# Forty blocks instead of forty-six: the two parts of a mixture of experts share a block per expert

### What does this kernel compute?

```python
x = x + 0.5 * moe(layernorm(x), router_w, expert_fc, expert_proj)   # mixture 0
x = x + attention(layernorm(x), Wqk, bqk, Wgate, bgate, Wproj, bproj)  # 16 heads, windows, causal
x = x + 0.5 * moe(layernorm(x), router_w, expert_fc, expert_proj)   # mixture 1

def moe(x, router_w, expert_fc, expert_proj):        # E = 8 experts, 128 -> 512 -> 128
    expert_ids = argmax(softmax(x @ router_w.T))     # one expert per row
    h = square(relu(x @ expert_fc[e]))               # only e = the row's expert counts
    return h @ expert_proj[e].T
```

### What was edited?

The second part of a mixture goes on filling the last block of each expert, which the first part left unfilled. So 32 + 8 = 40 blocks do, 20 pairs. The first part's whole blocks come first, then the 8 shared ones, then whole blocks of the second part. Mixture 0 is now parted into 16 and 16 tiles. Only the whole blocks that are certain to exist can be loaded before the second part is scattered: `CROSS` falls from 9 and 13 pairs to 4 and 6. The first gather waits for 12 pairs of mixture 0 instead of 10. In mixture 1, choice, ranks and counts of the late tiles come before the block loop; their inverse roots and scaling move to GpSimd, and all blocks are put out after the last scatter. The work that `ffn(0, ...)` of VectorE does between blocks, from `NP - 8` on, is written as before.

```diff
-SEG = ((slice(0, 12), slice(12, N_TILES)), (slice(0, 20), slice(20, N_TILES)))
+SEG = ((slice(0, 16), slice(16, N_TILES)), (slice(0, 20), slice(20, N_TILES)))
 SEG_TILES = [[s.stop - s.start for s in segs] for segs in SEG]
-MOST = max(max(n) for n in SEG_TILES)
-NBS = [[n + E - 1 for n in ns] for ns in SEG_TILES]
-BLOCK0 = [(0, n[0]) for n in NBS]
-NB = sum(NBS[0])
+MOST = max(max(n) for n in SEG_TILES) + 1
+
+
+NB = 40
+NBS = [[ns[0] + E, NB] for ns in SEG_TILES]
+FULL = [ns[0] - (E - 1) for ns in SEG_TILES]
 SCALE = HEAD ** -0.5
 EPS = 1e-5
 BIG = 1e30
 NP = NB // 2
-CROSS = [n[0] // 2 for n in NBS]
+CROSS = [n // 2 for n in FULL]
...
-LN1 = (slice(0, 6), slice(6, 12), slice(12, 22), slice(22, N_TILES))
+LN1 = (slice(0, 8), slice(8, 16), slice(16, 24), slice(24, N_TILES))
 LN2 = (slice(0, 12), slice(12, 20), slice(20, N_TILES))
-LN_TILES = max(s.stop - s.start for s in (*LN1, *LN2))
+LN_TILES = max(LN1[1].stop, *(s.stop - s.start for s in (*LN1, *LN2)))
...
-        EARLY_OUT = 6
-
-        LATE = ((0, 8), (8, NBS[1][0]), (NBS[1][0], NB))
+        LATE = ((0, 8), (8, 2 * CROSS[1]), (2 * CROSS[1], NB))
...
-                    pool.wait_ge(st_s[v], 16 * (CROSS[0] + 1 if h == 0 else NP))
+                    pool.wait_ge(st_s[v], 16 * (NBS[0][h] // 2))
                 for t in range(SEG[0][h].start, SEG[0][h].stop):
                     pool.indirect_dma_start(
-                        out=yg[:, t, :], out_offset=None, in_=y_d[0:(BLOCK0[0][h] + NBS[0][h]) * 128, :],
+                        out=yg[:, t, :], out_offset=None, in_=y_d[0:NBS[0][h] * 128, :],
...
-                if 3 <= i < 7:
+                if 3 <= i:
...
-            put_out(range(0, EARLY_OUT))
-            normalise(pool, 1, (rstd_s, len(SEG[0]) + 3), SEG[1][1])
-            scatter(1, 1, SEG[1][1], 8)
-            put_out(range(EARLY_OUT, NB))
+            for i in range(5, B):
+                roots(i + 3, batch(i))
+                normalise(pool, 1, (root_s, i + 3), batch(i))
+            scatter(1, 1, SEG[1][1], 10)
+            put_out(range(NB))
...
-            act.wait_ge(slot_s, 1)
+            act.wait_ge(expert_s, 1)
             act.wait_ge(ffn_w_s, 32)
 
-            ffn(0, {CROSS[0] - 2: [lambda: act.wait_ge(slot_s, 2)]})
+
+            ffn(0, {SEG_TILES[0][0] // 2 - 2: [lambda: act.wait_ge(expert_s, 2)]})
...
-            act.wait_ge(slot_s, 3)
-            ffn(1, {0: [lambda: square_sums(13, batch(B - 2))], 1: [lambda: square_sums(14, batch(B - 1))],
-
-                    CROSS[1] - 2: [lambda: act.wait_ge(slot_s, 4)]},
-                before=[lambda: route_copy(1, 14, (2, 4)), lambda: route_copy(1, 15, (2, 4))])
+            act.wait_ge(expert_s, 3)
+            ffn(1, {
+                    SEG_TILES[1][0] // 2 - 2: [lambda: act.wait_ge(expert_s, 4)]},
+                before=[lambda: route_copy(1, 14, (2, 4)), lambda: route_copy(1, 15, (2, 4)),
+                        lambda: square_sums(14, batch(B - 1))])
...
+                if h:
+                    step(nc.vector.tensor_tensor(n_tok[:, :], n_tok[:, :], left[:, f, :], ALU.add))
+
                 step(nc.vector.tensor_tensor(by_expert(over, k), n_tok[:, :].unsqueeze(2).to_broadcast([128, E, k]),
-                                             const("full_blocks")[:, 0:k].unsqueeze(1).to_broadcast([128, E, k]), ALU.is_gt))
+                                             const("full_blocks")[:, 1:k + 1].unsqueeze(1).to_broadcast([128, E, k]),
+                                             ALU.is_gt if h else ALU.is_ge))
...
+            def bases(f, h):
+
+                k = SEG_TILES[f][h]
+                first = by_expert(before, k)[:, :, 0]
+                if h == 0:
+                    step(nc.vector.tensor_copy(whole[:, f:f + 1], blk_end[:, E - 1:E]))
+                    step(nc.vector.tensor_tensor(shared[:, f, :], const("block_no")[:, 0:E], whole[:, f:f + 1].to_broadcast([128, E]),
+                                                 ALU.add))
+                    step(nc.vector.scalar_tensor_tensor(left[:, f, :], n_blk[:, :], -128.0, n_tok[:, :], ALU.mult, ALU.add))
+                    step(nc.vector.tensor_scalar(limit[:, :], blk_end[:, :], 128.0, None, ALU.mult))
+                    step(nc.vector.tensor_tensor(base[:, :], blk_end[:, :], n_blk[:, :], ALU.subtract))
+                    step(nc.vector.scalar_tensor_tensor(base[:, :], base[:, :], 128.0, first, ALU.mult, ALU.subtract))
+                    step(nc.vector.tensor_tensor(shift[:, :], shared[:, f, :], blk_end[:, :], ALU.subtract))
+                    return
+
+                step(nc.vector.tensor_scalar(limit[:, :], shared[:, f, :], 1.0, 128.0, ALU.add, ALU.mult))
+                step(nc.vector.scalar_tensor_tensor(base[:, :], shared[:, f, :], 128.0, first, ALU.mult, ALU.subtract))
+                step(nc.vector.tensor_tensor(base[:, :], base[:, :], left[:, f, :], ALU.add))
+                step(nc.vector.tensor_tensor(shift[:, :], blk_end[:, :], n_blk[:, :], ALU.subtract))
+                step(nc.vector.tensor_tensor(shift[:, :], shift[:, :], whole[:, f:f + 1].to_broadcast([128, E]), ALU.add))
+                step(nc.vector.scalar_tensor_tensor(shift[:, :], shift[:, :], float(E - 1), shared[:, f, :],
+                                                    ALU.add, ALU.subtract))
+
             def place_blocks(f, h):
 
-                k, blocks, b0 = SEG_TILES[f][h], NBS[f][h], BLOCK0[f][h]
-                step(nc.vector.tensor_tensor(base[:, :], blk_end[:, :], n_blk[:, :], ALU.subtract))
-                step(nc.vector.scalar_tensor_tensor(base[:, :], base[:, :], 128.0, by_expert(before, k)[:, :, 0],
-                                                    ALU.mult, ALU.subtract))
-                step(nc.vector.tensor_tensor(past[:, 0:blocks, :],
-                                             const("block_no")[0:1, 0:blocks].unsqueeze(2).to_broadcast([1, blocks, E]),
-                                             blk_end[0:1, :].unsqueeze(1).to_broadcast([1, blocks, E]), ALU.is_ge))
-                step(nc.vector.tensor_reduce(expert_f[:, 0:blocks], past[:, 0:blocks, :], AX.X, ALU.add))
-                step(nc.vector.tensor_scalar(expert[:, b0:b0 + blocks], expert_f[:, 0:blocks], float(E - 1), None, ALU.min))
+                a, b = (0, SEG_TILES[f][0]) if h == 0 else (SEG_TILES[f][0], NB)
+                blocks = b - a
+                if h == 0:
+                    step(nc.vector.tensor_tensor(past[:, 0:blocks, :],
+                                                 const("block_no")[0:1, 0:blocks].unsqueeze(2).to_broadcast([1, blocks, E]),
+                                                 blk_end[0:1, :].unsqueeze(1).to_broadcast([1, blocks, E]), ALU.is_ge))
+                    step(nc.vector.tensor_reduce(expert_f[:, 0:blocks], past[:, 0:blocks, :], AX.X, ALU.add))
+
+                    step(nc.vector.tensor_tensor(later[:, f, :], const("block_no")[0:1, 0:NB],
+                                                 whole[0:1, f:f + 1].to_broadcast([1, NB]), ALU.subtract))
+                    step(nc.vector.scalar_tensor_tensor(in_shared[:, 0:blocks], later[:, f, 0:blocks], float(-E),
+                                                        past[:, 0:blocks, E - 1], ALU.add, ALU.mult))
+                else:
+                    step(nc.vector.tensor_scalar(limit[0:1, :], blk_end[0:1, :], float(E), None, ALU.add))
+                    step(nc.vector.tensor_tensor(past[:, 0:blocks, :], later[:, f, a:b].unsqueeze(2).to_broadcast([1, blocks, E]),
+                                                 limit[0:1, :].unsqueeze(1).to_broadcast([1, blocks, E]), ALU.is_ge))
+                    step(nc.vector.tensor_reduce(expert_f[:, 0:blocks], past[:, 0:blocks, :], AX.X, ALU.add))
+
+                    step(nc.vector.scalar_tensor_tensor(in_shared[:, 0:blocks], later[:, f, a:b], float(E), later[:, f, a:b],
+                                                        ALU.is_lt, ALU.mult))
+                step(nc.vector.tensor_tensor(expert_f[:, 0:blocks], expert_f[:, 0:blocks], in_shared[:, 0:blocks], ALU.add))
+                nc.vector.tensor_scalar(expert[:, a:b], expert_f[:, 0:blocks], float(E - 1), None,
+                                        ALU.min).then_inc(expert_s, 1)
 
             def place_tokens(f, h, b):
 
                 k = SEG_TILES[f][h]
                 ranks = bank[b][:, 0:k * E].rearrange("p (t e) -> p t e", e=E)
+                each = lambda a: a.unsqueeze(1).to_broadcast([128, k, E])
                 step(nc.vector.tensor_tensor(by_expert(place, k), by_expert(before, k),
                                              base[:, :].unsqueeze(2).to_broadcast([128, E, k]), ALU.add))
                 step(nc.vector.tensor_tensor(slot_e[:, 0:k, :], by_expert(place, k).rearrange("p e t -> p t e"), ranks,
                                              ALU.add))
+
+                step(nc.vector.tensor_tensor(beyond[:, 0:k, :], slot_e[:, 0:k, :], each(limit[:, :]), ALU.is_ge))
```

(63 more changed lines are left out.)

### What did one profiled run look like?

One profiled execution on the slowest core, in us unless ns is written; L12 is line 12 of the kernel. 1 busy time (PEld: TensorE's weight loads), 2 busy tenths in 40 slices (PEclk: granted clock), 3 DMA queues, 4 the chain that ended last, 5 costly groups with the idle time before them and its releaser, 6 DMA issues.

```text
span 480.5 us, 10035 instructions
## 1 busy us (share of the span) xinstructions
PE 399.6 (83%) x2836; PEld 373.4 (78%) x2837; DVE 317.0 (66%) x674; ACT 284.3 (59%) x875; POOL 242.1 (50%) x246
## 2 busy tenths in 40 slices
PE   1941899999987779967999989995946979999990
PEld 1941799999985667957897979794935969999990
DVE  4877245557773797997798696959883584545550
ACT  2321477767746565863789686854513747767750
POOL 4047770071206786771558181715573347777541
PEclk9999999999999876995999898978666889999996
DMA  8981332243213853250527152122124413362210
GB/s 253 409 252 44 94 120 72 74 112 91 66 45 92 178 110 90 58 119 2 136 58 162 29 126 68 23 56 35 67 100 138 130 31 118 106 178 61 73 33 1
DMA packets 85356, 48.17 MB, mean 100 GB/s; under 512 B 45873, under 2 KB 80313, under 8 KB 85072
## 3 DMA queue, kind: packets, MB, share of 16 engines
q1 hardware_dynamic: 80272, 37.32, 29.8%
q0 software_dynamic: 5056, 10.52, 7.1%
HBM read 25.66 MB, written 22.98 MB: 101 GB/s over the span
## 4 chain that ended last, share of the span: by engine, by line
PE 59%; DVE 17%; POOL 9%; issue 6%; DMA 4%; ACT 3%; POOLq 0%; DVEq 0%; SPq 0%
PE bank L1268 17%; PE bank L1259 17%; PE bank L1346 4%; POOL late_rows_d L483 4%; PE bank L1378 4%; POOL rows_d L483 3%; PE bank L1356 3%; PE bank L1250 2%; PE bank L1327 2%; ACT late L696 2%; DVE osh L1018 2%; DVE fcb L1038 2%; PE bank L1234 2%; PE bank L1344 2%; POOL late L502 1%
## 5 line engine op out<-in xcount | busy, mean ns | idle before, releaser
L1268 PE MATMUL bank<-wo,hT 128*128 x736 | 102.3, 283 | 5.2 <-ACT hT L618 5.2
L917 DVE TENSOR_SCALAR hT<-bank 128x512 f32<-128x512 f32 x92 | 63.6, 692 | 61.2 <-PE bank L1259 60.7
L1259 PE MATMUL bank<-xT,fcb 128*128 128x128 f32 x736 | 101.9, 283 | 0.7 <-ACT xT L602 0.7
L1268 PEld LDWEIGHTS bank<-wo,hT 128*128 128x128 f32 x736 | 91.2, 195 | 6.5 <-issue 5.9
L1259 PEld LDWEIGHTS bank<-xT,fcb 128*128 128x128 f32 x736 | 93.7, 199 | 1.5 <-ACT xT L602 1.5
L612 ACT ACTIVATE fcb<-fc 128x512 f32 x92 | 57.7, 629 | 52.7 <-PE bank L1259 52.7
L493 POOL DMA_INDIRECT out_rows<-late x46 | 45.3, 984 | 38.0 <-DVE late L926 27.9
L618 ACT ACTIVATE hT<-hT 128x512 f32<-128x512 f32 x92 | 57.6, 627 | 10.2 <-DVE hT L917 9.9
L696 ACT ACTIVATE late<-bank,nmax 128x128 f32<-128x128 f32 (+1 forms) x128 | 50.2, 396 | 5.1 <-DVE nmax L979 4.6
L1346 PE MATMUL bank<-kT,qT 128*128 128x128 f32 (+4 forms) x256 | 52.5, 337 | 0.0
L706 ACT ACTIVATE PT<-bank 128x384 f32<-128x384 f32 (+1 forms) x56 | 28.7, 513 | 37.1 <-PE bank L1356 37.0
(11 more groups left out here) (133 smaller groups left out, 793.1 us busy)
## 6 DMA issues: line engine op xcount, KB each, us to landing
ks<-k_d SPq DMA_DIRECT2D x32, 192.0 KB, 3.2
late_rows_d<-hT SPq DMA_DIRECT2D x5, 1028.0 KB, 6.9
rows_d<-late SPq DMA_DIRECT2D x2, 1472.0 KB
xs<-rows_d SPq DMA_DIRECT2D x23, 128.0 KB
y_d<-ys SPq DMA_DIRECT2D x46, 64.0 KB
xs<-late_rows_d SPq DMA_DIRECT2D x23, 128.0 KB
late<-late_rows_d SPq DMA_DIRECT2D x2, 1225.5 KB, 6.5
fc<-in_w_fc SPq DMA_DIRECT2D x1, 2048.0 KB, 16.6
```

Of the source, the lines that this page charges most:

```text
L917: nc.vector.tensor_scalar(hT[:, v, :, :].rearrange("p k c -> p (k c)"), bank[v][:, :], 0.0, None, ALU.max).then_inc(r_s, 1)
L1259: mm = pe.matmul(bank[v][:, k * 128:(k + 1) * 128], fcb[:, v, k * 128:(k + 1) * 128], xT[:, v, :], start=True, stop=True)
L1268: mm = pe.matmul(bank[OUT_BANK[f] + v][:, 0:128], hT[:, v, k, :], wo[:, ds(e, 1), k, :], start=(k == 0), stop=(k == KT - 1))
```

### How long did it take before?

| | before |
|---|---|
| median of three runs | 481.65 us |
| profiled execution, its own time | 482.25 us |
| its span | 480.5 us |
| PE busy (TensorE matmul) | 399.6 us, 83% |
| DVE busy (VectorE) | 317.0 us, 66% |
| ACT busy (ScalarE) | 284.3 us, 59% |
| POOL busy (GpSimd) | 242.1 us, 50% |
| second and first products of the experts (L1268, L1259), share of the chain that ended last | 17% and 17% |

### What was predicted before the run?

The prediction took TensorE to bound the block loop in both mixtures, about 4.05 and 3.8 us a pair. It summed 481.65 + 9 (first mixture) - 7 (second) + 1.5 (slower clock) to about 485 us, range 476 to 493.

### Did it help?

New time over old: 1.0461, so slower.

The changed kernel took 503.15 us (median of ten, 497.01 to 508.75), against 481.18 us (median of ten, 475.06 to 485.55) for the kernel before: 22.0 us more, a ratio of 1.0461 with a 95% interval of 1.0397 to 1.0525. Medians and ranges here take in all executions, ratios and intervals only those in the faster of the chip's two states. The profiled execution took 502.12 us and has a span of 500.0 us.

The account below looks back on a forecast made before the run.

Parts of the forecast that it names:

- the largest term: Mixture 0, pair 12: VectorE waits for the first gathered batches and holds its relu back some 14 us, +14.
- The later start: Before mixture 0's loop: sixteen tiles scattered instead of twelve, 5.4 us, plus about 3 us for routing and slot arithmetic, +8.5.
- The earlier crossing: Mixture 0, before pair 4: the loop waits for late scatters, load landing near 79, wanted near 75.5, +3.5.
- a general allowance: Whole kernel: a slower clock after the new idle stretches, +1.5 us.
- Three pairs fewer: Block loops: three pairs saved, worth 12.1 us in mixture 0 and 11.6 in mixture 1 if rows arrive in time.
- After the loop: Behind mixture 0's loop: four gathers instead of eight stand ahead of the next residual, -5 us.
- Mixture 1: Second mixture: wait of some 9 us before pair 6, late load takes back 1, loop ends earlier, -7 us net.

### Why was the prediction wrong?

The forecast was slower, 485 us, with a range of 476 to 493; the changed kernel took 503.15 us. The direction and the mechanisms held, and the sizes did not: it forecast +3.4 us and got +22.0 (+19.5 between the two profiled spans).

**The main cause is the gather of mixture 0, which now starts in the very pair in which VectorE adds the first gathered batch.** The first gather waits for 12 pairs, VectorE's additions begin in pair 12 and stand in front of the relu. VectorE waits 8.86, 3.37 and 3.83 us for the three batches, and the eight pairs from there to the end of the loop take 47.6 us instead of 30.7, +16.9. It is shown twice: in the kernel before, with 46 blocks and only the gather's start moved to the pair of the first addition, the time went from 480.7 to 501.04 us (ratio 1.049, 1.0444 to 1.0537), as much as the whole change costs; in the changed kernel, with only the additions and what follows from them moved three to four pairs later, the loop's end came 16.4 us earlier and the time fell to 491.14 us (ratio to before 1.0296 instead of 1.0461), although the stretch behind the loop, where squares and roots then stood, was 5.9 us longer. The prediction named this as the largest term, at +14; it was 2.9 us too low. The gather is the largest cause and not the only one: without its wait the kernel is still slower than before.

**The later start.** Sixteen tiles are routed and scattered ahead of the loop instead of twelve. The forecast was +8.5, the trace has +10.3 (first product at 61.05 instead of 50.77), and with only the split into 16 and 16 tiles put into the kernel before it is +9.2. The term was a little under-sized.

**The earlier crossing.** The loop now waits for all late scatters before pair 4. The forecast was +3.5: scatters landed near 77, the load near 79, pair 4 due at 75.5. Measured, the last scatter landed at 78.06, SyncE took about 1 us before it issued the load, and the load landed at 81.21, with pair 4 due at 76.09. TensorE stood idle for 5.2 us, and with the slower products after it (two groups of eight took 1.92 and 1.91 us where eight take 1.06 in the steady loop) the first twelve pairs lost 6.8 us, twice the forecast. SyncE's instructions were left out of the sum, and the slower products stood only in a general allowance. The crossing alone, set into the kernel before together with the 16 and 16 split, moved the loop's end by 7.9 us against the split without it.

**Three pairs fewer** were set at 12.1 us in mixture 0 and gave 11.6: the forecast divided the whole loop, with its slow first products and the time up to the last store, by 23 and got 4.05 us a pair, and the steady loop has 3.86. These four terms make up mixture 0's loop: 10.3 + 6.8 + 16.9 - 11.6 = 22.4, as measured, against 13.9 forecast. The later start and the earlier crossing cost 17.1 us together, as much as the gather; even without the gather's wait the 11.6 us of the three pairs would have been eaten in this loop.

**After the loop** five us were to come back, because only four gathers stand ahead of the next residual instead of eight. VectorE does add that residual 4.5 us earlier, 12.7 us after the loop's last products instead of 17.2, and its wait of 4.40 us is gone. But from the loop's last products to mixture 1's first product the profiled executions took 227.8 us after and 227.5 before, +0.3 instead of -5: the largest miss of the sum. Only 2.5 us of the gain were left when VectorE came to the attention's first gates (42.1 instead of 44.6 us after the loop's last products). Why it went is open. The gain itself is real in the kernel before: with the split into 16 and 16 tiles alone this stretch took 223.5 us, and with the earlier crossing added 224.0. And with the same attention code as the changed kernel, only two transfers of mixture 1 swapped, it took 221.0. One visible loss on the way is not the answer: VectorE's centring of eight tiles took 5.75 us instead of 1.22, beside two operations of GpSimd, but in the kernel before the same two operations fell on another operation of VectorE, which took 4.12 us where it takes 0.56 after. And of the two kernels with 223.5 and 224.0 us, the first had the short centring and the second the long one.

**Mixture 1** was to give 7 us back and gave 3.0 (first to last products 98.3 us before, 95.3 after). TensorE waits 11.96 us before pair 6, where 9 were forecast: the load of that pair took 8.57 us, not the 3.9 read from the trace before, since it stands behind a transfer of 1806 KB, 28 blocks of late residual rows instead of 19. The prediction saw that transfer grow and gave it 1 us. With the two transfers swapped the load took 2.42 us, the wait 5.10, and the loop 90.3 us. The Trainium skill, "DMA: Bandwidth & Descriptors", section on queues, rings and completion order, says that on each DMA engine the descriptors of a ring are consumed in ring order; both traces agree with it.

What was wrong, then, was no single step: all the costs were set too low and all three gains too high. The misses, largest first: the stretch behind the first loop 5.3 us, mixture 1's loop 4.0, the crossing 3.3, the gather 2.9, the later start 1.8, the three pairs 0.5. The allowance of 1.5 us for the slower clock after waits is contained in those measured figures and was too small: about 1.7 us were lost after pair 4 alone.

### What carries over to other kernels?

When fewer iterations are bought by merging parts, list everything that is placed by a count from the loop's end or start: here the consumers stood at `NP - 8`, the producer's start went from 10 pairs to 12, and a slack of five pairs became none without a line of the consumer changing. An in-order engine that waits for another's result inside a loop passes its whole wait on to the loop, so a consumer is placed by the producer's latency (here one store, four gathers and their landing, 9 to 10 us for the first batch and 5 more for each next), not by where it stood in the loop. And the scatters are the other clock: 32 of them, most 1.26 us apart and 41.4 us from the first to the last, are not shortened by fewer blocks, so part sizes that let the loop begin late or cross early give the saved pairs back.

### What did the runs show of the hardware?

After each of its long waits TensorE ran at half rate for some microseconds: after the 5.16, 8.54, 3.39 and 11.96 us of the changed kernel its first full groups of eight took 1.9 to 2.07 us instead of 1.06. After 1.06 us without matmul, between pair 12's two halves, it did not (1.15 us). Windows of the changed kernel, the second products of pairs 12 and 13 after 8.54 and 3.39 us without matmul: stretch, us, busy times, granted clock, DMA share, GB/s.

```profile
129.60:131.70 2.10, 2.05 (x9) 2.06 (x10) 0.00 (x0) 0.43 (x1) 1.50 (x2) 0.50 0.32 86
140.00:142.00 2.00, 1.92 (x9) 1.93 (x10) 0.76 (x2) 1.09 (x2) 0.82 (x1) 0.50 0.37 98
```

A granted clock of 0.50 is 1.2 GHz instead of 2.4. From 50 to 143, the loop of the kernel before without such waits, it is 1.00; from 60 to 165 after the change it is 0.92. A shorter wait cost something too: with the 16 and 16 split alone, TensorE stood still for 2.70 us and restarted at full rate (1.15 us for eight), but the groups of eight that began 1.3 and 3.0 us after the restart took 1.92 and 1.77 us. The granted clock does not show every slow start: the first products of mixture 0's loop took 2.08 us for eight in both kernels (at 50.77 and at 61.05), while the windows over them give 1.00.

The second observation is VectorE's slowed operation. The timelines of VectorE and GpSimd of the changed kernel in the same stretch:

```profile
188.11 5.75 DVE L822 SCALAR_TENSOR_TENSOR rows<-rowsum,rows 128x1024 f32<-128x1024 f32 x1
...
195.36 0.56 DVE L1056 TENSOR_TENSOR scm<-sc,lmax 128x384 f32<-128x384 f32 x1
...
188.59 3.18 POOL L534 TENSOR_TENSOR rows<-rows,bproj 128x1536 f32<-128x1536 f32 x1
191.72 1.04 POOL L332 TENSOR_TENSOR xb<-rows,rstd 128x512 f32<-128x512 f32 x1
```

And of the kernel before:

```profile
168.76 1.22 DVE L809 SCALAR_TENSOR_TENSOR rows<-rowsum,rows 128x1024 f32<-128x1024 f32 x1
...
172.57 4.12 DVE L997 TENSOR_TENSOR scm<-sc,lmax 128x384 f32<-128x384 f32 x1
...
172.07 3.20 POOL L524 TENSOR_TENSOR rows<-rows,bproj 128x1536 f32<-128x1536 f32 x1
```

In both kernels the operation of VectorE that falls together with GpSimd's pair of operations is the slow one: the centring after (5.75 us instead of 1.22), the subtraction `scm` before (4.12 us instead of 0.56). While GpSimd was issuing gathers, before, the centring took 1.22 us. After, it ends at 193.86, about 1.1 us after GpSimd's two operations (192.76), as if it had stood still for their 4.2 us. The Trainium skill, "SBUF — State Buffer", section on the two separate sides, tells of a port pair that VectorE and GpSimd share as an exclusive lock, also for VectorE operations with two SBUF inputs beside a GpSimd operation that reads SBUF; both traces agree, with 4.5 and 3.6 us more for these operations. By the recorded starts the centring began 0.48 us ahead of GpSimd's operation and was still the one held up, which these traces do not explain.
